# One PSUM ring of seven banks, in TensorE's order, in place of three score banks and a ring of four

## The diff under test

One ring of seven banks holds scores and all other tiles, in the order in which TensorE makes them. Each tile takes the next bank. Before it writes, TensorE waits for the reader of what that bank held, be it the exponential of a score or the reader of an item. The two items that close a group of maxima are placed as before, but no longer count as 0.3 of load when the next group is dealt. The number of matmuls, exponentials and reductions is the same, and so is the order of kinds of work in a slot.

```diff
-RB, SB = 4, 3
+RB = 7
...
     for q in range(1, 5 if more else 4):
         fill(at, quad * q - early, *max_items(q % 4))
         at = quad * q - early
-        deal(at, (0, 1), [("whole", q % 4), ("shift", q % 4)], 0.3)
+        out[at].append(("whole", q % 4))
+        out[at + 1].append(("shift", q % 4))
...
 class Plan:
     def __init__(self, kind):
         self.kind, self.items = kind, plan(kind)
         self.bank, self.turn, self.number, self.uses = {}, {}, {}, [0] * RB
-        n = 0
-        for here in self.items:
+        self.before, self.last = {}, [None] * RB
+        n = entries = 0
+
+        def claim(what):
+            nonlocal n
+            k = n % RB
+            self.bank[what], self.turn[what], self.before[what] = k, self.uses[k], self.last[k]
+            n += 1
+            return k
+
+        for h, here in enumerate(self.items):
+            if kind in "FML":
+                for i in (2 * h, 2 * h + 1):
+                    self.last[claim(i)] = i
             for it in here:
                 for i in range(BANKS.get(it[0], 0)):
-                    self.bank[it, i], self.turn[it, i], self.number[it, i] = n % RB, self.uses[n % RB] + 1, n + 1
-                    self.uses[n % RB] += 1
-                    n += 1
-        self.entries = n
+                    k = claim((it, i))
+                    entries += 1
+                    self.uses[k] += 1
+                    self.turn[it, i], self.number[it, i], self.last[k] = self.uses[k], entries, "ring"
+        self.entries = entries
...
+def earlier_score(kind, k):
+    last = [PLANS[was].last[k] for was in {"P": "", "F": "", "M": "FM", "L": "M", "X": "L"}[kind]]
+    last = [i for i in last if i is not None and i != "ring"]
+    return max(last) - 4 * SLOTS if last else None
...
-        ps = ctx.enter_context(nc.psum_tensor("scores", [128, SB, 512], F32))
         pm = ctx.enter_context(nc.psum_tensor("ring", [128, RB, 512], F32))
...
+            def claim(part, what, turn):
+                k, before = PLANS[part.kind].bank[what], PLANS[part.kind].before[what]
+                if before is None:
+                    score = earlier_score(part.kind, k)
+                    if score is not None:
+                        pe.wait_ge(exped, part, score + 1)
+                elif before != "ring":
+                    pe.wait_ge(exped, part, before + 1)
+                    return pm[:, k, :]
+                pe.wait_ge(freed[k], part, turn)
+                return pm[:, k, :]
+
             def take(part, it, i=0):
-                k, turn = PLANS[part.kind].bank[it, i], PLANS[part.kind].turn[it, i]
-                pe.wait_ge(freed[k], part, turn - 1)
-                return pm[:, k, :]
+                return claim(part, (it, i), PLANS[part.kind].turn[it, i] - 1)
...
             def scores(part, n, pair):
...
                         i = 4 * n + 2 * pair + side
-                        k = i % SB
-                        before = i - SB if i >= SB else max(j for j in range(4 * SLOTS) if j % SB == k) - 4 * SLOTS
-                        pe.wait_ge(exped, part, before + 1)
+                        dst = claim(part, i, PLANS[part.kind].turn[i])
                         pe.wait_ge(rowed[g], part, row_no(g))
                         on = slice(64 * side, 64 * side + (SR + 2 if step else PR))
-                        mm = eng.matmul(ps[0:m, k, q0:T], kst[g][step][on, pair, k0:k0 + m],
+                        mm = eng.matmul(dst[0:m, q0:T], kst[g][step][on, pair, k0:k0 + m],
...
-                    eng.activation(prob[0:m, n % 2, j, q0:T], ps[0:m, i % SB, q0:T], ACT.Exp, scale=SCALE).then_inc(exped.sem, 1)
+                    eng.activation(prob[0:m, n % 2, j, q0:T], pm[0:m, PLANS[part.kind].bank[i], q0:T], ACT.Exp, scale=SCALE).then_inc(exped.sem, 1)
...
                 elif what == "whole":
                     g = it[1]
-                    for last in max_items(g)[0][-RB:]:
-                        for side in range(2):
-                            read(dve, part, last, side)
+                    newest = {bank_of(part, it, i): (it, i) for it in max_items(g)[0] for i in range(BANKS[it[0]])}
+                    for last, i in newest.values():
+                        read(dve, part, last, i)
```

More of the change, by code:

```diff
@@ L206, in plan @@
         at = quad * q - early
-        deal(at, (0, 1), [("whole", q % 4), ("shift", q % 4)], 0.3)
-    for n, here in enumerate(out):
-        assert n % 2 or not any(it[0] in WHOLE_ARRAY for it in here)
+        out[at].append(("whole", q % 4))
+        out[at + 1].append(("shift", q % 4))
     return [sorted(here, key=lambda it: it[0] in WHOLE_ARRAY) for here in out]
```

## The program it belongs to

```python
q, k, v = heads(ln(x) @ Wq + bq), heads(ln(x) @ Wk + bk), heads(ln(x) @ Wv + bv)
y = softmax(causal(q @ k.T / 4)) @ v
qc, kc, vc = heads(ln(x) @ Wcq + bcq), heads(ctx @ Wck + bck), heads(ctx @ Wcv + bcv)
y = y + softmax(qc @ kc.T / 4) @ vc
x = x + tanh(g_xattn) * (y @ Wp + bp)
x = x + tanh(g_ffn) * (experts_top4(ln(x)) + swiglu(ln(x), Ws1, Ws3, Ws2))
```

## Where the time went without the edit

| | |
|---|---|
| median of 3 runs | 5116.02 us (5109.0 to 5119.99) |
| profiled execution, own time | 5115.94 us |
| its span in the trace | 5113.9 us |
| mean granted TensorE clock | 0.951 |
| busy share of the span: TensorE / weight loads | 87% / 35% |
| VectorE / ScalarE / GpSimd | 69% / 54% / 32% |

### One profiled run, no edit

One profiled execution on the slowest core, in us unless ns is written; L12 is line 12 of the kernel. 1 busy time (PEld: TensorE's weight loads), 2 busy tenths in 40 slices (PEclk: granted clock), 3 DMA queues, 4 the chain that ended last, 5 costly groups with the idle time before them and its releaser, 6 DMA issues. The chain is left out here.

```text
span 5113.9 us, 87880 instructions
## 1 busy us (share of the span) xinstructions
PE 4424.1 (87%) x30693; PEld 1778.5 (35%) x30693; DVE 3524.5 (69%) x7733; ACT 2756.2 (54%) x5523; POOL 1642.3 (32%) x2168
## 2 busy tenths in 40 slices
PE   5999998999999989899999898998989997498882
PEld 2233332323232323233323233333333232377772
DVE  5777777776768677777777777777777774344443
ACT  1665556565556555555556565655555655254541
POOL 1122323232323232222313232323232312388883
PEclk7999999999999999999999999999999998699996
DMA  3232324232323333333333333323233333688888
GB/s 113 68 83 70 100 74 106 70 105 70 98 69 104 79 101 81 93 78 92 84 93 90 94 89 82 100 72 103 68 103 78 101 91 108 169 150 149 151 149 239
DMA packets 384061, 514.14 MB, mean 101 GB/s; under 512 B 84628, under 2 KB 248324, under 8 KB 383680
## 3 DMA queue, kind: packets, MB, share of 16 engines
q1 hardware_dynamic: 288720, 380.51, 27.9%
q0 software_dynamic: 87728, 115.39, 12.4%
q10 hardware_dynamic: 7232, 13.26, 0.8%
HBM read 288.49 MB, written 201.27 MB: 96 GB/s over the span
## 5 line engine op out<-in xcount | busy, mean ns | idle before, releaser
L696 ACT ACTIVATE prob<-scores 128x512 f32<-128x512 f32 (+3 forms) x4352 | 2197.5, 557 | 1481.2 <-PE scores L485 1469.2
L892 DVE TENSOR_REDUCE pmx<-ring 128x1 f32<-128x512 f32 (+1 forms) x3328 | 1982.6, 660 | 263.4 <-PE ring L567 259.7
L485 PE MATMUL scores<-stacks 64*128 64x512 bf16 (+1 forms) x8704 | 1627.5, 373 | 216.7 <-ACT prob L696 188.8
L509 PE MATMUL outs<-prob,vt 128*32 128x512 f32 x8704 | 1115.5, 586 | 4.3 <-POOL prob L1095 4.0
L485 PEld LDWEIGHTS scores<-stacks 64*128 64x128 bf16 (+1 forms) x8704 | 355.3, 95 | 1575.8 <-ACT prob L696 1021.5
L567 PE MATMUL ring<-stacks 64*128 64x512 bf16 x3072 | 765.1, 391 | 113.1 <-DVE pmx L892 101.8
L1095 POOL TENSOR_SCALAR_AFFINE_SELECT prob<-prob 128x512 f32<-128x512 f32 x256 | 162.4, 634 | 1196.9 <-ACT prob L696 1195.0
L892 DVE TENSOR_REDUCE mc<-ring 128x1 f32<-128x128 f32 (+3 forms) x1024 | 433.8, 481 | 152.5 <-PE ring L592 146.4
L1620 POOL DMA_INDIRECT scratch_sums<-e_yo,e_tok x320 | 495.9, 1550 | 120.3 <-issue 82.9
L1165 POOL TENSOR_TENSOR split<-rest,split 128x512 bf16<-128x512 f32 (+1 forms) x224 | 218.7, 976 | 978.9 <-DVE split L987 976.4
L984 DVE SCALAR_TENSOR_TENSOR rest<-ring,bcol,split 128x512 f32<-128x512 f32 (+1 forms) x224 | 153.1, 684 | 355.6 <-ACT split L730 354.9
(11 more groups left out here) (168 smaller groups left out, 3735.2 us busy)
## 6 DMA issues: line engine op xcount, KB each, us to landing
stacks<-scratch_parts SPq DMA_DIRECT2D x1536, 64.0 KB, 2.8
stacks<-scratch_parts SPq DMA_DIRECT2D x768, 68.1 KB, 2.6
scratch_parts<-split SPq DMA_DIRECT2D x64, 768.0 KB, 4.0
e_xin<-scratch_slots SPq DMA_DIRECT2D x160, 289.0 KB, 3.7
scratch_parts<-split SPq DMA_DIRECT2D x32, 816.8 KB, 4.4
num<-oc POOLq DMA_DIRECT2D x256, 64.0 KB, 2.4
den<-scratch_inverses POOLq DMA_DIRECT2D x63, 256.0 KB, 7.0
ct<-in_ctx_t_dram SPq DMA_DIRECT2D x16, 800.5 KB, 5.6
```

The costliest lines, as they stand in the source:

```text
L485: mm = eng.matmul(ps[0:m, k, q0:T], kst[g][step][on, pair, k0:k0 + m], qst[g][step][on, pair, qc + q0:qc + T], start=step == 0, stop=step ...
L509: mm = eng.matmul(po[32 * j:32 * j + 32, q0:T], vt[ch][0:m, VW * vi + VE * hl:VW * vi + VE * hl + 32], prob[0:m, n % 2, j, q0:T], start=kt ...
L696: eng.activation(prob[0:m, n % 2, j, q0:T], ps[0:m, i % SB, q0:T], ACT.Exp, scale=SCALE).then_inc(exped.sem, 1)
L892: eng.tensor_reduce(dst, src, AX.X, ALU.max).then_inc(free_of(part, it, side), 1)
```

## Expected

The prediction took TensorE, working in program order, to set the pace. Of a ceiling of 679 x 0.41 = 278 us it kept 278 x 0.6 = 167: 5116 - 167 = 4949, predicted as 4950 us, range 4855 to 5060.

## On the chip

Faster: a run takes 4.3% less time than it did.

The kernel with the ring of seven takes 4892.23 us (median of 4 runs, 4890.81 to 4900.64), against 5115.4 us before: ratio 0.9568, 95% interval 0.9551 to 0.9585.

A forecast was written before the change was run, and what follows sets the result against it.

The forecast's parts named there:

- TensorE sets the pace and its wait for exponentials is what the change takes away: Attention slots: TensorE, busy 246.26 of 270 us, paces; most of its 679 score waits for exponentials, 188.8 us, go away.
- Each wait costs about 0.41 us, and 679 of them make a ceiling of 278 us: Second score pairs: next work starts after 0.86 us when waiting, 0.45 otherwise; 679 x 0.41 = 278 us at most.
- Seven banks give the maxima about what their ring of four did: Full half slots: the seven shared banks serve the maxima about as the ring of four did; no gain counted.
- Part is given back where scores meet late maxima: Scores: TensorE now meets late maxima there too, already held 101.8 us by them; 40% of the 278 us ceiling lost.
- Banks held long by the bfloat16 splits of the projections might make it slower: Split products hold back scores: 0.1 us more in each of 1088 slots beyond the gain, about 5225 us; slower 0.10.
- the scores' term: Score waits for exponentials removed in most of 679 places: 278 us at most.
- the items' term: Gain for maxima and other item tiles from the shared ring: the forecast counted none.

## Review

### Why the prediction was right, and where it was wrong

The main cause of the 223 us is that one ring of seven PSUM banks, in the order in which TensorE makes its tiles, loosens two waits of TensorE at once. Before, a score waited for the exponential of the score three back, and an item (mostly a product for row maxima) for the reader of the item tile four back. With the first wait put back into the ring of seven the kernel took 5046 us, with the second 5042, with both 5215, and without either 4892. Wait instructions at the same places that are always satisfied, about twice as many, cost 11 and 21 us. So the score's wait is worth at least some 142 us and the items' 129 us. What both together are worth, 323 us, is reduced by what the shared ring costs: with both old waits kept, it was 97 us slower than the separate rings.

- *TensorE sets the pace and its wait for exponentials is what the change takes away.* Right, for one of the two waits. These waits fell from 679 to 30 and came back as 665 when the score's old wait was put back, at 153 us.
- *Each wait costs about 0.41 us, and 679 of them make a ceiling of 278 us.* The term was mis-sized. The score's wait is worth some 142 us with the cost of the instructions taken off, and 170 us on top of the old item wait: 0.21 to 0.26 us for each of the 665 waits. The 0.41 us was the difference between one waiting pair of scores and one that waits for nothing. Before the change, a slot's second score pair took 0.86 us on average; after it, it still takes 0.73 and not 0.45. What the ring put in the wait's place fits this: scores wait 136 times, 93 us, for a maximum, their weight loads wait 425 us for maxima and still 243 us for exponentials.
- *Seven banks give the maxima about what their ring of four did.* This is the step that failed: the sum has no gain for them. The ring lends them score banks: the cross maxima's waits for VectorE fell from 274 to 41, and the wait for the item tile four back, put back alone, costs 150 us. Separate rings of four banks for scores and three for items take 5420 us, 300 us more than three and four, which shows how tightly the items were held.
- *Part is given back where scores meet late maxima.* Something of this size is given back: with both old waits kept, the ring's own rule makes the kernel 97 us slower than before (5215 against 5118 us). Some 16 us of it may be the mere wait instructions: there are 1825 more, and 3772 always satisfied ones cost 32 us. The estimate was 111 us. In that run scores wait for maxima 34 times, 43 us, and their weight loads 144 us, which they never did before the change. That these waits carry the 97 us is likely but not shown.
- *Banks held long by the bfloat16 splits of the projections might make it slower.* The kernel got faster. If there is such a cost, it is part of what the ring gives back; it wasn't separated.

That the sum came out close (167 us forecast, 223 measured) is in part luck: the scores' term was too large by about as much as the items' term was missing. In measured terms the sum is 323 us for both waits less 97, against the forecast's 278 less 111.

The change also deals the maxima otherwise over the half slots. This had no part that shows: with the old deal the ring of seven took 4883 us against 4892, with ratios to before whose 95% intervals overlap.

The Trainium skill, Perfetto Trace Analysis, Optimization Strategy, says that the same gap repeated on the engine that should be saturated can mean that SBUF or PSUM has no room for the next tile. The trace agrees: of 679 gaps ahead of scores, 0.28 us on average, 30 were left, with the same eight banks shared out otherwise. The Trainium skill, Perfetto Trace Analysis, Matmuls, has independent matmul groups rotate through PSUM banks so that reading one overlaps making the next. Here both kernels rotate, and what differs is which tile's reader each write waits for: 5115 us with two rings, 4892 with one.

### What to carry to other kernels

When one in-order producer feeds two readers from two sets of buffers, count what each tile waits for in the order of making, not within its own set; in this kernel one shared ring held each of the two waits off, where moving a bank between the sets cost 300 us. The idle time that a profile puts down to a wait need not be what the wait is worth: before the change it showed 188.8 us for exponentials and 101.8 for maxima, and yet the two waits, put back alone, cost 153 and 150 us. Test each by putting the old wait back into the new kernel, and put an always satisfied wait beside it, so that the cost of the instruction is known.

### What the runs showed of the hardware

A stand-alone semaphore wait on TensorE's queue that is already satisfied is nearly free here: 2046 more of them cost 11 us and 1726 cost 21 us, some 5 and 12 ns each.

TensorE's mean granted clock was 0.951 before the change and 0.946 after it. It was lower in two runs: 0.933 with the old item wait put back, and 0.923 with separate rings of four banks for scores and three for items. The weighted-value matmuls took 586 and 582 ns on average before and after, and 595 and 605 ns in those two runs. So part of what these runs lost came through the clock. In the weighted-value matmuls alone, the old item wait shows 26 us more busy time than the change (1108.0 to 1134.3 us), and the rings of four and three 40 us more than before (1115.5 to 1155.2 us). If TensorE had had work all the time, the lower clock would account for about 74 of the 150 us and 166 of the 300 us; this is an estimate from span and granted clock, and too high, since TensorE is also idle.

With the old score wait the clock was 0.954 and these matmuls took 584 ns; with both old waits it was 0.942. Before the change the cross maxima waited for VectorE 274 times, against 105 with the old item wait put back, and yet the clock was higher. So these waits don't order the runs, and what lowers the clock was not tested.
